# Two-layer graph network on 8 cores: bias on TensorE, the split of u on VectorE, adjacency bits widened by pairs of tiles, whole-tile planes, and a new order on all engines

## The diff under test

- The bias is added on TensorE: a second product, of a row of ones with the bias row, accumulates into `ps_z`. ScalarE takes ReLU straight from there; the copy of z and the addition on GpSimd are gone, and `relu` has two buffers.
- The split of u: ScalarE writes the high part, VectorE does three subtractions (one with a bf16 result). It was four operations on GpSimd.
- Planes are expanded for a whole tile at a time (8 instructions of 128x256 words instead of 16 of 128x128), into two buffers; only the last tile goes by halves.
- Bits are gathered into small rings and widened by pairs of tiles, near and own blocks in one instruction. The wide blocks of saved pairs overlap in memory: a pair's near blocks lie where the next pair's own blocks go, so a pair is widened after all hop-2 products of the pair before it. Row N of the stored bits is zero and stands for absent nodes, in place of a cleared buffer.
- Factors of 2 are moved so that the degree chain is one operation shorter.
- All engines get a new order per tile (`EXPAND` to `HOP2`) and in the last steps; the last saved pair is widened at step 76, not its tiles at 82 and 83.

```diff
-PLANES = 3
-NOWHERE = 60000.0
+NOWHERE = float(N + BLOCKS)
-PART_AT = [4, 4, 5, 6, 7, 7, 8]
+EXPAND = 2
+MEAN = 3
+WEIGH = 4
+NORM = 5
+SPREAD = 6
+SPLIT = 10
+HOP2 = 10
...
-HOP2_FROM = 48
-HOP2_DENSE = 6
-HOP2_AT = {t: HOP2_FROM + t + max(t - HOP2_DENSE + 1, 0) for t in range(SAVED)}
-HOP2_AT.update({t: 2 * (t + LATER) + PART_AT[3] + 1 for t in range(SAVED, TILES)})
-BITS_EARLY = 3
-BITS_RING = 6
+SAVED_PAIRS = [tuple(range(t, min(t + 2, SAVED))) for t in range(0, SAVED, 2)]
+SAVED_PAIR_AT = [49, 51, 53, 56, 59, 61, 64, 66, 69, 72, 76]
+FAR_PAIRS = [(t, t + 1) for t in range(SAVED, TILES, 2)]
+FAR_PAIR_AT = [2 * pair[0] + HOP2 for pair in FAR_PAIRS]
+HOP2_AT = {t: at + i for pair, at in zip(SAVED_PAIRS, SAVED_PAIR_AT) for i, t in enumerate(pair)}
+HOP2_AT.update({t: 2 * t + HOP2 for t in range(SAVED, TILES)})
+BITS_EARLY = 4
...
+        def tile_at(k, since, count=TILES):
+            t, odd = divmod(k - since, 2)
+            return [t] if not odd and 0 <= t < count else []
...
 # GpSimd, per step
-                rounds = rounds_of(k)
-                if 3 in rounds and rounds[3] < TILES:
-                    t = rounds[3]
-                    pool.wait_ge(weigh_saved, t + 1)
-                    if t > 0:
-                        pool.wait_ge(norm2_ready, t)
-                    pool.tensor_tensor(zb[:, :], z[:, :], bias[:, :], ALU.add).then_inc(z_read, 1)
-                if 3 in rounds and rounds[3] >= LATER:
-                    split_u(rounds[3] - LATER)
-                for i, t in enumerate(HOP2):
-                    if HOP2_AT[t] - BITS_EARLY == k:
-                        load_bits(i)
+                for pair in WIDEN_ORDER:
+                    for n in range(len(pair)):
+                        if WIDEN_AT[pair] - BITS_EARLY + n == k:
+                            load_bits(pair, n)
+                for t in tile_at(k, 1):
+                    load_cat(t)
...
 # ScalarE
+            def save_weighed(m):
+                act.wait_ge(weighed, m + 1)
+                if m < TILES:
+                    if m >= 2:
+                        act.wait_ge(moments_ready, m - 1)
+                    ins = act.activation(relu[:, m % 2], ps_z, ACT.Relu)
...
+                if m >= LATER:
+                    t = m - LATER
...
+                    act.activation(u_of(t)[:, 0:D], ps_u[:, 0:D], ACT.Copy)
+                    if t < SAVED:
+                        act.activation(own_term[:, t * D:(t + 1) * D], ps_u[:, D:2 * D], ACT.Copy)
+                    if t > 0:
+                        act.wait_ge(u_split, t)
+                    act.activation(u[:, :], ps_u[:, 0:D], ACT.Copy).then_inc(weigh_saved, 1)
...
             for k in range(LAST_STEP + 1):
...
                 if 1 <= k <= NH:
                     save_bytes(k - 1)
+                for m in tile_at(k, WEIGH, ROUNDS):
+                    save_turned(m)
                 if k < NH - 1:
                     count(k)
+                for m in tile_at(k, WEIGH, ROUNDS):
+                    save_weighed(m)
...
 # TensorE
-                    mm = pe.matmul(ps_z, catT[:, :], w_cat[:, :], start=True, stop=True, skip_group_check=True)
+                    pe.matmul(ps_z, catT[:, :], w_cat[:, :], start=True, stop=False, skip_group_check=True)
+                    mm = pe.matmul(ps_z, ones[0:1, :], bias[0:1, :], start=False, stop=True, skip_group_check=True)
...
+                for m in tile_at(k, WEIGH, ROUNDS):
+                    weigh_round(m)
+                if k % 2 == 1 and 3 <= k < NH:
+                    hop1(k - 2)
                 if k < NH:
                     pack(k)
                 for r, step in list_steps(k):
                     list_nodes(r, step)
-                if 1 in rounds_of(k):
-                    turn_round(rounds_of(k)[1])
-                for n in spread_at(k):
-                    hop1(n)
-                if 2 in rounds_of(k):
-                    weigh_round(rounds_of(k)[2])
+                if k % 2 == 0 and 2 <= k <= NH:
+                    hop1(k - 2)
+                if k == NH:
+                    hop1(NH - 1)
+                for t in hop2_at(k):
+                    hop2(t)
+                for m in tile_at(k, MEAN, ROUNDS):
+                    turn_round(m)
...
 # VectorE
+            def widen(pair):
+                i, used = before_pair(pair)
+                saved, n = pair[0] < SAVED, len(pair)
+                ring, landed = (saved_listed, saved_landed) if saved else (far_listed, far_landed)
+                dve.wait_ge(landed[i % 2], 32 * (i // 2) + 16 * n)
+                if i > 0:
+                    dve.wait_ge(hop2_done, used)
+                words = ring[:, i % 2, 0:n].bitcast(U32).rearrange("p n (j a) -> p n j a", a=TB // 4)
+                to = wide[:, 0:n, i * OWN:i * OWN + SAVED] if saved else far_wide[:, :, :, :]
...
+            def split_u(t):
+                hi, mid, lo = (u_of(t)[:, n * D:(n + 1) * D] for n in range(3))
+                dve.wait_ge(weigh_saved, t + LATER + 1)
+                if t > 0:
+                    dve.wait_ge(u_split, t)
+                dve.tensor_tensor(mid, u[:, :], hi, ALU.subtract)
+                chained(dve.tensor_tensor(rest[:, :], u[:, :], hi, ALU.subtract))
+                dve.tensor_tensor(lo, rest[:, :], mid, ALU.subtract).then_inc(u_split, 1)
...
+                for t in tile_at(k, EXPAND, TILES - 1):
+                    expand(t)
+                if k == NH - 1:
+                    expand(TILES - 1, (0,))
+                if k == NH:
+                    expand(TILES - 1, (1,))
+                for t in tile_at(k, SPREAD):
+                    level(t)
+                for t in tile_at(k, SPLIT):
+                    split_u(t)
+                for t in tile_at(k, NORM):
+                    layer(t)
+                for pair in WIDEN_ORDER:
+                    if WIDEN_AT[pair] == k:
...
+                        widen(pair)
+                for t in tile_at(k, MEAN):
+                    mean(t)
```

More of the change, by code:

```diff
@@ L75, in list_of @@
     return sum(t - OWN >= first for first in READY_FROM)
-HOP2_FROM = 48
-HOP2_DENSE = 6
-HOP2_AT = {t: HOP2_FROM + t + max(t - HOP2_DENSE + 1, 0) for t in range(SAVED)}
-HOP2_AT.update({t: 2 * (t + LATER) + PART_AT[3] + 1 for t in range(SAVED, TILES)})
-HOP2 = sorted(range(TILES), key=lambda t: (HOP2_AT[t], t))
-HOP2_POS = {t: i for i, t in enumerate(HOP2)}
-BITS_EARLY = 3
-BITS_RING = 6
+SAVED_PAIRS = [tuple(range(t, min(t + 2, SAVED))) for t in range(0, SAVED, 2)]
[4 more added lines that the diff above has]
+HOP2_AT.update({t: 2 * t + HOP2 for t in range(SAVED, TILES)})
+HOP2_ORDER = sorted(range(TILES), key=lambda t: (HOP2_AT[t], -t))
+HOP2_POS = {t: i for i, t in enumerate(HOP2_ORDER)}
+WIDEN_AT = {**dict(zip(SAVED_PAIRS, SAVED_PAIR_AT)), **dict(zip(FAR_PAIRS, FAR_PAIR_AT))}
+WIDEN_ORDER = sorted(WIDEN_AT, key=lambda pair: (WIDEN_AT[pair], -pair[0]))
+WIDEN_POS = {pair: i for i, pair in enumerate(WIDEN_ORDER)}
+PAIR_OF = {t: pair for pair in WIDEN_ORDER for t in pair}
+BITS_EARLY = 4
+WIDE_END = OWN * len(SAVED_PAIRS) + NEAR
 LAST_STEP = max(HOP2_AT.values())
@@ L253, in gnn_kernel @@
         cat_landed = [sem(f"cat_landed{n}") for n in range(CATS)]
-        bits_landed = [sem(f"bits_landed{n}") for n in range(BITS_RING)]
+        saved_landed = [sem(f"saved_landed{n}") for n in range(2)]
+        far_landed = [sem(f"far_landed{n}") for n in range(2)]
         bits_stored = sem("bits_stored")
-        listed_cleared = sem("listed_cleared")
         own_listed = sem("own_listed")
@@ L278, in gnn_kernel @@
         y_ready = sem("y_ready")
-        u_step = sem("u_step")
         u_split = sem("u_split")
@@ L335, in bytes_of @@
                 return saved_bytes[:, half * HB:(half + 1) * HB, t * TB:(t + 1) * TB]
-            return far_bytes[:, half]
+            return far_bytes[:, t % 2, half * HB:(half + 1) * HB]
         def y_of(t):
@@ L342, in u_of, with hop2_at, wide_of, before_pair @@
             return u_parts[:, t if t < SAVED else SAVED + (t - SAVED) % U_RING]
[L344 to L351, removed]
+        def tile_at(k, since, count=TILES):
+            t, odd = divmod(k - since, 2)
+            return [t] if not odd and 0 <= t < count else []
+        def hop2_at(k):
+            return [t for t in HOP2_ORDER if HOP2_AT[t] == k]
+        def wide_of(t, j):
+            return wide[:, t % 2, t // 2 * OWN + j] if t < SAVED else far_wide[:, (t - SAVED) % 2, j - OWN]
+        def before_pair(pair):
+            pairs = SAVED_PAIRS if pair[0] < SAVED else FAR_PAIRS
+            i = pairs.index(pair)
+            return i, HOP2_POS[pairs[i - 1][-1]] + 1 if i > 0 else 0
         def list_steps(k):
@@ L379, in _ @@
             sp.dma_start(others[:, :], mine).then_inc(others_landed, 16)
+            sp.wait_ge(dve_cleared, 1)
+            sp.dma_start(bits[N:N + 1, :], reached_bytes[0:1, :, :].rearrange("p b s -> p (b s)")[:, 0:ROW]
+                         ).then_inc(bits_stored, 16)
```

(113 more changed lines are left out.)

139 lines of the change are left out of this document (32 added, 107 removed).

## The computation

```python
def gnn0(X, adj, W, b):
    deg = jnp.clip(jnp.sum(adj, axis=1, keepdims=True) + 1.0, 1.0, None)
    h_neigh = (adj @ X + X) / deg
    z = jnp.concatenate([X, h_neigh], axis=1) @ W + b
    out = jax.nn.relu(z)
    norm = jnp.linalg.norm(out, axis=1, keepdims=True)
    return out / jnp.maximum(norm, 1e-12)

def gnn1(x, adj, W):                      # two hops
    for k in range(2):
        x = jnp.tanh(jnp.concatenate([adj @ x, x], axis=1) @ W[k])
    return x

y   = layernorm(x + gnn0(x, adj, L0_gnn_W, L0_gnn_b))    # x: 8192 x 64
out = layernorm(y + gnn1(y, adj, L1_gnn_W))             # adj: 8192 x 8192, float32, 0 or 1, sparse
```

## Baseline

| | us |
|---|---|
| measured, median of three runs (lowest, highest) | 657.7 (650.37, 661.15) |
| the profiled execution: its time | 649.56 |
| its span on the slowest core | 647.8 |
| spans of the eight cores | 634.2 to 647.8 |
| busy: PE, DVE, ACT, POOL | 476.1, 473.1, 367.1, 408.8 |

### One profiled run, no edit

How to read it: one execution, slowest core, us unless ns; L and a number is a source line. 1 busy time by engine, 2 the same in 40 slices (tenths; PEclk the granted TensorE clock), 3 DMA queues, 4 the chain that set the end, 5 groups by cost and what they waited for, 6 DMA issues and landing times.

```text
span 647.8 us, 19327 instructions; the slowest of 8 cores (634.2 to 647.8 us)
## 1 busy us (share of the span) xinstructions
PE 476.1 (73%) x7738; PEld 438.5 (68%) x7738; DVE 473.1 (73%) x1708; ACT 367.1 (57%) x521; POOL 408.8 (63%) x515
## 2 busy tenths in 40 slices
PE   0127869685996877968768788878788787996782
PEld 0126859674985767857668677877677677886682
DVE  0498798688887798867688687777777777874552
ACT  1676666656667757587766555555555556611310
POOL 4597566575677657768656866666676668666201
PEclk9997977878797769778876888989988988897887
DMA  6999998898888986999999996777768750000000
GB/s 224 314 325 325 334 324 272 278 323 308 289 276 307 312 288 248 329 330 325 364 293 319 332 338 239 265 282 271 266 222 312 285 167 13 10 13 11 6 3 22
DMA packets 15776, 158.16 MB, mean 244 GB/s; under 512 B 5200, under 2 KB 5210, under 8 KB 6340
## 3 DMA queue, kind: packets, MB, share of 16 engines
q0 software_dynamic: 13024, 151.53, 68.6%
q1 hardware_dynamic: 2656, 5.32, 2.8%
HBM read 160.30 MB, written 3.01 MB: 252 GB/s over the span
## 4 chain that ended last, share of the span: by engine, by line
POOL 23%; PE 22%; DVE 20%; issue 16%; ACT 9%; DMA 6%; another core or an unknown queue 1%; POOLq 1%; DVEq 0%; ACTq 0%
PE ps_hop L703 12%; ACT signs L595 8%; POOL raw L433 6%; DVE marks L890 5%; POOL listed_bits L466 5%; DVE planes L916 4%; DMA cat<-x,listed 4%; PE ps_pack L691 3%; POOL cat L441 3%; PE ps_pack L814 3%; PE ps_hop L763 2%; POOL zb L543 2%; PE ps_hop L725 2%; DVE wide L916 2%; DMA raw<-adj,listed 2%
## 5 line engine op out<-in xcount | busy, mean ns | idle before, releaser
L703 PE MATMUL ps_hop<-x_parts,planes 128*128 128x193 bf16 x2368 | 266.9, 280 | 38.5 <-DVE planes L916 23.8
L703 PEld LDWEIGHTS ps_hop<-x_parts,planes 128*128 128x128 fp8e4 x2368 | 239.9, 112 | 60.0 <-DVE planes L916 33.5
L595 ACT ACTIVATE signs<-raw 128x4096 uint8<-128x4096 uint32 x74 | 267.0, 3609 | 13.2 <-DMA raw<-adj,listed 13.2
L433 POOL DMA_INDIRECT raw<-adj,listed x74 | 112.0, 1513 | 136.7 <-DVE marks L890 54.6
L890 DVE TENSOR_SCALAR marks<-raw 128x4096 uint8<-128x4096 f32 x74 | 174.2, 2353 | 23.0 <-DMA raw<-adj,listed 22.6
L691 PE MATMUL ps_pack<-pow,marks 128*128 128x16 bf16 x2368 | 73.0, 170 | 65.7 <-DVE marks L890 61.2
L691 PEld LDWEIGHTS ps_pack<-pow,marks 128*128 128x128 fp8e4 x2368 | 68.5, 97 | 71.6 <-DVE marks L890 64.9
L916 DVE TENSOR_SCALAR planes<-saved_bytes 128x128 uint32<-128x128 uint32 x336 | 69.0, 284 | 0.0
L1031 DVE SCALAR_TENSOR_TENSOR x<-relu,rnorm,cat 128x64 f32<-128x64 f32 x37 | 10.5, 285 | 78.1 <-POOL rnorm L522 74.6
L622 ACT ACTIVATE relu<-zb 128x64 f32<-128x64 f32 x37 | 9.5, 257 | 100.6 <-POOL zb L543 100.6
L441 POOL DMA_INDIRECT cat<-x,listed x37 | 57.3, 1550 | 11.5 <-issue 11.5
(11 more groups left out here) (143 smaller groups left out, 592.7 us busy)
## 6 DMA issues: line engine op xcount, KB each, us to landing
bits<-saved_bytes SPq DMA_DIRECT2D x1, 2688.0 KB, 16.1
x_raw<-x SPq DMA_DIRECT2D x1, 2048.0 KB, 18.3
raw<-adj,listed POOLq DMA_INDIRECT x74
cat<-x,listed POOLq DMA_INDIRECT x37
listed_bits<-bits,listed POOLq DMA_INDIRECT x37
out<-result SPq DMA_DIRECT2D x2, 128.0 KB, 2.7
w_x<-w SPq DMA_DIRECT2D x4, 16.0 KB
others<-mine SPq DMA_DIRECT2D x1, 32.0 KB, 3.0
```

Source lines behind the costliest of these rows:

```text
L433: pool.indirect_dma_start(raw[:, n % RAWS, :], None, adj_halves, bass.IndirectOffsetOnAxis(ap=listed[:, 1 + half, t:t + 1], axis=0), bound ...
L595: act.activation(signs[:, :], raw[:, n % RAWS, :].bitcast(U32), ACT.Sign, accum_out=nonzero[:, n // 2, n % 2:n % 2 + 1]).then_inc(counted, 1)
L703: mm = pe.matmul(ps_hop1[:, 0:PARTS], planes[:, n % PLANES, b, :], x_parts[:, half * HB + b, 0:PARTS], start=half == 0 and b == 0, stop=ha ...
```

## Measured

Slower: a run takes 4.2% more time than it did.

The changed kernel took 678.06 us (median of five runs, 675.95 to 711.27); the kernel before, run beside it, 651.28 us (650.34 to 661.15). The ratio is 1.0415, with a 95% interval of 1.0366 to 1.0464: slower by 4%, where 622 us and a gain were forecast.

The account below looks back on a forecast made before the run. The prediction took the stream to be bound by row transfers and how soon GpSimd can ask for the next. From 657.7 us it subtracted 20 (tail) and 15 (stream) for 622.7, say 622 us, range 597 to 648.

Parts of the forecast that it names:

- its 83% DMA share rise, 15 us: Stream of adjacency rows: late share rises half way to the early 95%, about 12 us; the early part gives another 3.
- The wait of ReLU for the bias goes: ScalarE's 96.3 us wait for the bias add goes, mostly slack, as transfers and marks set the pace.
- VectorE comes out even: VectorE: three more operations per tile, about 0.8 us, offset by widening pairs with half the instructions or fewer.
- The tail gives 20 us: After the last row: 20 of 23 us counted, since transposes, products and saves between the engines stay.
- 15 of split and bias: Tail, GpSimd: split and bias operations taken off, about 2.2 us for each of seven tiles, 15 us.
- 8 of gathers: Tail, GpSimd queue: about half of thirteen bit gathers (17.2 us) are issued before it, 8 us.
- The way to the other side, 675 us: Stream: marks and raw buffers 0.5 us late in each of 74 steps, tail giving only 20; slower by over 2%: 0.10.
- The sum starts from 657.7 us: Starting time of the whole kernel, from which the forecast subtracted 20 and 15 us.

## Review

### Why the prediction was wrong

**The main cause of the measured 4.2%** is where the new order puts the mean of a tile: on VectorE ahead of the marks of the next half, right behind the last products of hop 1. VectorE takes its instructions in order, so marks whose data had landed stood behind a mean that waited 66.1 us for hop 1 and 22.6 us for a gather (7.5 and 0 us before), and ScalarE's counts stood behind the transpose that the mean feeds (29.5 us). Both free the raw buffers, so the transfers were asked for late. With the mean moved behind the next marks, and the transpose, products and norms one step later with it, the ratio fell from 1.0415 to 1.0156; with the gather of the tile's features issued three steps sooner besides, to 1.007. What looks like a second cause lies in the same order: in every other step the packing of the marks stands behind 64 products of hop 1 on TensorE, and ScalarE, which saves the packed bits ahead of its count, waited for them 125.4 us (52.0 before). With the planes by half tiles and the packing ahead of hop 1, besides the two edits, these waits were again 52.5 us and the ratio 0.9747, and all of the change's other parts were still in; the two halves of this edit were not run apart. The Trainium skill, "TensorE: Matmul & The Clock Gate", section "Architectural detail: the array is 16× 32×32, not 1× 128×128", says that the queues of ScalarE and VectorE are strictly first in, first out; the trace agrees: a mark started at 270.07 us, right behind the mean, after 3.79 us of idle time that was the mean's.

These shares are those of the measured time, which is that of the die with the longer spans. On the other die the changed kernel lost 1.6%; with the later mean and the sooner gather it still lost about 1% (643 us for 636), and with the third edit besides it gained 4% (611 us for 636). Why one die loses more to the early mean was not looked for.

Point by point:

- *The stream is bound by the transfers and by how soon GpSimd can ask, and relieving GpSimd lets its 83% DMA share rise, 15 us.* The bound was named rightly; that less work on GpSimd would bring the transfers sooner is the step that failed. What the issue waits for are mostly marks and counts (159.1 us from 50 to 560 us), two things that GpSimd's load does not set; its busy time fell by 74 us and the last issue came 33 us later. The late stage's share (350 to 450 us) was 0.81, not 0.89. I priced operations and never followed the new order of the queues, though the diff shows that the mean had gone from step 2t+4 to 2t+3 behind a hop 1 of the same step. In the kernel with the three edits the share did rise, to 0.95.
- *The wait of ReLU for the bias goes, but most of it was slack.* The wait went (96.3 us before). That it was slack fits, but a kernel that lost time elsewhere does not show it, and the move was not undone alone. The bias product costs little in its new place: without it the ratio was 1.0358 for 1.0415, within the uncertainty of both.
- *VectorE comes out even.* Its busy time fell by 57 us, better than forecast, and the kernel still lost time, as VectorE stood in waits.
- *The tail gives 20 us: 15 of split and bias, 8 of gathers.* It gave 7 us, all of them ahead of hop 3 (77.0 to 70.0 us from the last raw issue). That the tail ran almost wholly through GpSimd was read too strongly: its own pieces were 34.7 us of the chain of waits from 540 to 620 us before the change, and TensorE's 13.6. In the changed kernel, from 576 to 646 us, they were 1.4 and 45.8: the chain left GpSimd, but TensorE's hop 1 and hop 2 were close behind. A part that leaves the chain is worth its time only down to the next engine's.
- *The way to the other side, 675 us: widening waits for the pair before it and VectorE carries the split, so marks come late by 0.5 us a step.* The size was near (678.06), the reason was not: VectorE waited 0.8 us in all for a pair's products from 50 to 560 us, and its own work shrank. The marks came late for a wait in the queue ahead of them, and I gave that side a chance of one in ten.
- *The sum starts from 657.7 us.* Beside the changed kernel the kernel before took 651.28 us, so the sum started 6 us too high; this is small beside the miss.

**The lower clock goes with the order; what it costs was not separated.** TensorE's granted clock in the slowest core's windows was 0.76 and 0.73 from 50 to 150 and from 350 to 450 us (0.81 and 0.90 before), and 0.85 and 0.95 in the kernel with the three edits, which has the same 7,812 products. So the order moves it: 32 products of hop 1 took 2.83 us at 2.4 GHz (in the kernel with the two edits) and 5.35 us at 1.2 GHz (in the kernel before), and the 64 in the turn shown took 8.22 us, the sum of the two: they began at the lower level (0.50 from 274.05 to 278.10 us), after a stretch of packing, small float32 products and waits. Inside a loop without slack these 2.5 us are paid in full. The Trainium skill, "TensorE: Matmul & The Clock Gate", section "What's actually happening", has a gate with these two levels that follows how busy TensorE has been; the rows agree in the levels.

**What stays open.** The edit that took the last 3% (1.007 to 0.9747) has two parts, planes by half tiles and the packing ahead of hop 1 in odd steps, and they were not run apart. TensorE's wait for marks before the packing fell from 54.7 to 24.3 us with it, which fits both; ScalarE's wait for the packed bits, from 121.3 to 52.5 us, speaks for the place of the packing. The same edit made the kernel slower by 2.5% while the mean was early: the waits for packed bits fell then too (125.4 to 34.2 us), but that for the transpose rose from 29.5 to 140.9 us. So neither part has a price of its own. That the early mean alone would slow the kernel before was not tried.

### What to carry to other kernels

When a change reorders the queues, write out for one period which instruction stands directly behind which wait on each in-order engine, and close the loop: if the work that frees the input buffers (here marks and counts) stands behind a result that needs a long product of the same step, the period comes near the sum of the engines' times and not their maximum. Put the work that frees buffers first, and give every consumer of a result one step of distance. Price the parts of a change together with their place: here the same edit cost 2.5% in one order and gained 3% in the other.

### What the runs showed of the hardware

- The granted clock depended on the order of equal work: with the same 7,812 products the mean over the span of the slowest core was 0.804 in the changed kernel and 0.879 with the three edits, and TensorE's busy time 519.2 and 482.9 us.
- GpSimd's power of one column (`rstd`, 128x1) took 608 ns on average from 50 to 540 us in the kernel before and 1047 ns in the changed one, though the median is the same (572 and 570 ns). The difference is seven powers of 2.37 to 2.70 us, and each of them lay over marks on VectorE and ended with them or up to 0.5 us later (283.28 and 283.31 us above); none of those that took 0.57 to 0.73 us began during marks. This reads as a GpSimd operation held until VectorE's marks end; no run tested it. The issues of raw halves point the same way: from 40 to 560 us the 18 that began during marks, or up to 0.35 us ahead of them, took 2.75 us in the median, the 48 others 1.13 us. What it cost the kernel was not measured.
- The same program can lose unequally on the two dies: 4.0% on the die with the longer spans and 1.6% on the other, at nearly equal clocks (0.807 and 0.815).
